# Row chunks of 1024 columns with quarter buffers, and a last chunk by row halves, in an adjacency product with residual layer norm

## The edit

A chunk has 1024 columns, so there are 8 chunks for each group and 32 in all. A load brings 1024 rows of a chunk as one 4 MB transfer: eight neighbouring rows on a partition, each a run of 4 KB; the ring still has three of them. The transposed chunk lies in four quarter buffers (column half by column parity), each single; a quarter is filled by two transposes, one for each row half, and VectorE goes through the eight transposes of a chunk in the order of TURN_ORDER. The x operand is spread anew for every chunk into one of two buffers, dropped x is kept instead, and the residual rows of x are loaded a second time. The last chunk is contracted by row halves, the first half's sums are copied and folded while the second is worked, and the last norm is shared by GpSimd and VectorE. The core of the diff:

```diff
     E = 2
+    RE = 8
     G = 4
     ROWS = N // G
     TILES = ROWS // P
-    UNITS = TILES // E
-    KC = 512
+    KC = 1024
     C = N // KC
-    BLOCKS = KC // (B * E)
-    J = KC // B
+    CHUNKS = G * C
+    BLOCKS = KC // (2 * B * E)
+    CW = KC // (P * E)
     COLS = TILES * B
-    W = N // (P * E)
-    PIECES = 4
-    WP = W // PIECES
-    STEPS = C // 2
-    WS = W // STEPS
-    HALVES = 2
-    UH = UNITS // HALVES
+    HALVES = TILES // RE
     RING = 3
     SPAN = TILES * D
     TH = TILES // 2
-    LAST = G * C * HALVES - 1
-    assert COLS == 512 and E * D == P and WS * E * D == 512 and SPAN == 2 * 512
-    adj_v = adj.rearrange("(g u p e) k -> g u p e k", u=UNITS, p=P, e=E)
-    x_v = x.rearrange("(w p e) d -> p w (e d)", p=P, e=E)
-    u_v = u.rearrange("(w p e) d -> p w (e d)", p=P, e=E)
-    out_v = out.rearrange("(w p e) d -> p w (e d)", p=P, e=E)
+    PIECE = CW * E * D
+    STAGES = 4
+    TURNS = Q * HALVES
+    LC = CHUNKS - 1
+    assert COLS == 512 and PIECE == 512 and SPAN == 2 * 512 and HALVES == 2 and TH == RE and BLOCKS == 2 * Q
+    adj_v = adj.rearrange("(g i p e) k -> g i p e k", i=HALVES, p=P, e=RE)
+    x_k = x.rearrange("(c w p e) d -> c p w (e d)", w=CW, p=P, e=E)
+    u_k = u.rearrange("(c w p e) d -> c p w (e d)", w=CW, p=P, e=E)
+    x_v = x.rearrange("(w p e) d -> p w (e d)", p=P, e=RE)
+    out_v = out.rearrange("(w p e) d -> p w (e d)", p=P, e=RE)
...
-        adj_in = sb("adj_in", [P, RING * UH, E * KC])
-        adj_t = sb("adj_t", [P, 2, J * COLS])
-        x_sb = sb("x_sb", [P, W * E * D])
-        x_rep = sb("x_rep", [P, W, Q, E * D])
-        x_drop = x_rep[:, W - WP:W, :, :].rearrange("p w q f -> p (w q f)")
+        adj_in = sb("adj_in", [P, RING, RE, KC])
+        adj_t = sb("adj_t", [P, Q, BLOCKS * COLS])
+        x_drop = sb("x_drop", [P, C, PIECE])
+        x_rep = sb("x_rep", [P, 2, Q, PIECE])
         sel = sb("sel", [P, P])
         fold = sb("fold", [P, D])
         sums = sb("sums", [P, TILES * P])
+        last_half = x_drop[:, 0:2, :].rearrange("p i f -> p (i f)")
+        x_in = sums[:, :].rearrange("p (i f) -> p i f", f=PIECE)
...
+        TURN_ORDER = ((0, 0), (1, 0), (2, 0), (0, 1), (3, 0), (1, 1), (2, 1), (3, 1))
+        def turns(n, q, i):
+            if n == LC:
+                return n * TURNS + i * Q + q + 1
+            return n * TURNS + TURN_ORDER.index((q, i)) + 1
...
-                for v in range(UH):
-                    dst = adj_in[:, (n % RING) * UH + v, :].rearrange("p (e k) -> p e k", e=E)
-                    landed = last_loaded[v] if n == LAST else adj_loaded[n % RING]
-                    sp.dma_start(dst, adj_v[g, i * UH + v, :, :, c * KC:(c + 1) * KC]).then_inc(landed, 16)
             for g in range(G):
                 for c in range(C):
                     for i in range(HALVES):
-                        load_half(g, c, i)
+                        n = (g * C + c) * HALVES + i
+                        if n >= RING:
+                            m, half = divmod(n - RING, HALVES)
+                            sp.wait_ge(turned, turns(m, Q - 1, half))
+                        sp.dma_start(adj_in[:, n % RING, :, :], adj_v[g, i, :, :, c * KC:(c + 1) * KC]).then_inc(adj_loaded[n % RING], 16)
...
+                if s >= 2:
+                    act.wait_ge(quarter_used, (s - 1) * Q)
                 for q in range(Q):
-                    nc.scalar.activation(x_rep[:, s * WS:(s + 1) * WS, q, :],
-                                         spread[q][:, :].rearrange("p (w f) -> p w f", f=E * D),
-                                         COPY).then_inc(spread_copied, 1)
+                    nc.scalar.activation(x_rep[:, s % 2, q, :], spread[q][:, :], COPY).then_inc(spread_copied, 1)
...
+            def turn(n, q, i):
+                m = n * HALVES + i
+                slot = m % RING
+                dve.wait_ge(adj_loaded[slot], (m // RING + 1) * 16)
+                if n > 0:
+                    dve.wait_ge(quarter_used, (n - 1) * Q + q + 1)
+                src = adj_in[:, slot, :, :].rearrange("p n (a k s e) -> p a e n k s", k=BLOCKS, s=B, e=E)
+                dst = adj_t[:, q, :].rearrange("p (k i n r) -> p i n k r", k=BLOCKS, i=HALVES, n=TH, r=B)
+                nc.vector.transpose(dst[:, i], src[:, q // E, q % E]).then_inc(turned, 1)
...
+            def chunk(g, c):
+                n = g * C + c
+                for turn_no, (q, i) in enumerate(TURN_ORDER):
+                    if turn_no == 3:
+                        if g == 0 and c + 1 < C:
+                            drop(c + 1)
+                        if g > 0 and c in (2, 3):
+                            row_stats(g - 1, c - 2)
+                        if g > 0 and c == 4:
+                            aggregate_stats(g - 1)
+                        if g > 0 and c == 5:
+                            add_eps(g - 1)
+                    if turn_no == 5 and g > 0 and c == 1:
+                        add_residual(g - 1)
+                    turn(n, q, i)
...
+            for g in range(G):
+                for c in range(C):
+                    if g * C + c < LC:
+                        chunk(g, c)
+            for i in range(HALVES):
+                for q in range(Q):
+                    turn(LC, q, i)
+            dve.wait_ge(h_loaded, G * 16)
+            last_rows_part(0)
+            last_rows_part(1)
...
+            def product(g, c, q, k, r, cols, start, stop):
+                half = k % 2
+                part = slice(r * B, (r + 1) * B)
+                w, kq = divmod(q // E * BLOCKS + k, Q)
+                col = (w * E + q % E) * D
+                return nc.tensor.matmul(acc[r][half * D:(half + 1) * D, cols],
+                                        x_rep[part, (g * C + c) % 2, kq, col:col + D],
+                                        adj_t[part, q, k * COLS:(k + 1) * COLS][:, cols], start=start, stop=stop)
+            def contract(g, c, q):
+                n = g * C + c
+                pe.wait_ge(turned, turns(n, q, 1))
+                if q == 0:
+                    pe.wait_ge(spread_copied, (n + 1) * Q)
+                for k in range(BLOCKS):
                     for r in range(Q):
-                        if c == 0 and j == 0 and g > 0:
+                        if c == 0 and q == 0 and k == 0 and g > 0:
                             pe.wait_ge(sums_copied, (g - 1) * Q + r + 1)
-                        part = slice(r * B, (r + 1) * B)
-                        last = nc.tensor.matmul(acc[r][half * D:(half + 1) * D, :],
-                                                x_rep[part, c * (W // C) + w, q, half * D:(half + 1) * D],
-                                                adj_t[part, c % 2, j * COLS:(j + 1) * COLS],
-                                                start=(c == 0 and j < 2), stop=(c == C - 1 and j >= J - 2))
-                last.then_inc(chunk_used, 1)
...
+                        last = product(g, c, q, k, r, slice(0, COLS), c == 0 and q == 0 and k < 2,
+                                       c == C - 1 and q == Q - 1 and k >= BLOCKS - 2)
+                last.then_inc(quarter_used, 1)
...
+            def contract_last(q, i):
+                pe.wait_ge(turned, turns(LC, q, i))
+                for k in range(BLOCKS):
+                    for r in range(Q):
+                        last = product(G - 1, C - 1, q, k, r, slice(i * COLS // 2, (i + 1) * COLS // 2),
+                                       i == 1 and q == 0 and k < 2, q == Q - 1 and k >= BLOCKS - 2)
+                last.then_inc(last_used, 1)
...
+            for g in range(G):
+                for c in range(C):
+                    n = g * C + c
+                    if n == LC:
+                        break
+                    contract(g, c, 0)
+                    contract(g, c, 1)
+                    if g > 0 and c == 1:
+                        pe.wait_ge(h_ready, 2 * g)
+                    spread_step(n + 1)
+                    contract(g, c, 2)
+                    contract(g, c, 3)
+                    if g > 0 and c == 0:
+                        fold_group(g - 1)
+            pe.wait_ge(spread_copied, CHUNKS * Q)
+            for q in range(Q):
+                contract_last(q, 0)
+            pe.wait_ge(sums_copied, G * Q)
+            fold_tiles(spread[0], sums, range(TH)).then_inc(last_agg, 1)
             for b in range(2):
-                pe.wait_ge(last_sums[0], 2 * b + 2)
-                pe.wait_ge(last_sums[1], 2 * b + 2)
-                fold_halves(b)
+                for k in range(TH // 2):
+                    n = TH + b * TH // 2 + k
+                    nc.tensor.matmul(spread[2 + b][:, k * D:(k + 1) * D], sums[:, n * P:(n + 1) * P], fold[:, :],
+                                     start=(k == 0), stop=False)
+            for q in range(Q):
+                contract_last(q, 1)
+            pe.wait_ge(last_sums, Q)
+            for b in range(2):
+                for k in range(TH // 2):
+                    n = b * TH // 2 + k
```

(271 more changed lines are left out.)

16 lines of the change are left out of this document (1 added, 15 removed).

## The program it belongs to

```python
keep = (u >= 0.1).astype(x.dtype)          # x, u: 8192 x 64, float32
x_drop = x * keep / (1.0 - 0.1)
y = x + jnp.matmul(adj, x_drop)            # adj: 8192 x 8192, float32, 268 MB
m = jnp.mean(y, axis=-1, keepdims=True)
v = jnp.var(y, axis=-1, keepdims=True)
out = (y - m) / jnp.sqrt(v + 1e-5)
```

## The kernel as it stood

| what | value |
|---|---|
| time, median of 3 (lowest to highest) | 748.01 us (747.85 to 748.11) |
| the profiled execution's own time | 750.63 us |
| its span in the trace | 748.6 us |
| PE, DVE, ACT, POOL busy | 552.2, 603.8, 25.2, 34.9 us |
| mean granted TensorE clock | 0.887 |
| moved by DMA | 275.91 MB, mean 369 GB/s |

### Profiler output for the unedited kernel

One profiled execution on the slowest core, in us unless ns is written; L12 is line 12 of the kernel. 1 busy time (PEld: TensorE's weight loads), 2 busy tenths in 40 slices (PEclk: granted clock), 3 DMA queues, 4 the chain that ended last, 5 costly groups with the idle time before them and its releaser, 6 DMA issues.

```text
span 748.6 us, 18192 instructions
## 1 busy us (share of the span) xinstructions
PE 552.2 (74%) x8512; PEld 216.1 (29%) x8512; DVE 603.8 (81%) x427; ACT 25.2 (3%) x49; POOL 34.9 (5%) x36
## 2 busy tenths in 40 slices
PE   1269788687887766867888787687779787668784
PEld 0023222232333222322244232222224332223333
DVE  1588987888879987888878988788887997788875
ACT  1011100111000000000010000000000000000000
POOL 4000000000000300000000040000000040000001
PEclk9998989899989899889899988989899888999987
DMA  9999999999999999999999999999999999999951
GB/s 292 361 387 387 387 386 387 382 379 386 386 385 385 379 388 386 386 386 383 387 386 377 383 389 387 386 381 383 386 386 386 383 379 391 387 384 386 387 203 29
DMA packets 143770, 275.91 MB, mean 369 GB/s; under 512 B 8400, under 2 KB 11472, under 8 KB 143696
## 3 DMA queue, kind: packets, MB, share of 16 engines
q1 hardware_dynamic: 139792, 268.73, 97.9%
q0 software_dynamic: 1296, 4.72, 1.9%
q10 hardware_dynamic: 2608, 1.31, 0.6%
HBM read 272.63 MB, written 2.10 MB: 367 GB/s over the span
## 4 chain that ended last, share of the span: by engine, by line
DMA 56%; DVE 27%; SPq 11%; issue 4%; PE 3%; DVEq 0%
DMA adj_in<-adj 56%; DVE adj_t L201 25%; SPq L144 11%; PE acc L315 1%; PE acc L332 1%; DVE stats L226 1%; DVE mean_var L230 0%; DVE h L286 0%; PE spread L341 0%; DVE h L220 0%; DVE sums L117 0%; DVE var_eps L244 0%; DVEq L60 0%; DVEq L197 0%; DVE var_eps L233 0%
## 5 line engine op out<-in xcount | busy, mean ns | idle before, releaser
L201 DVE STREAM_TRANSPOSE adj_t<-adj_in 128x2048 f32<-128x2048 f32 x254 | 571.7, 2290 | 119.0 <-DMA adj_in<-adj 118.9
L315 PE MATMUL acc<-adj_t,x_rep 32*64 32x512 f32 x8064 | 520.5, 668 | 169.8 <-DVE adj_t L201 169.8
L315 PEld LDWEIGHTS acc<-adj_t,x_rep 32*64 32x64 f32 x8064 | 192.9, 149 | 493.2 <-issue 276.5
L375 POOL TENSOR_TENSOR rstd<-var_eps,neg_half 128x16 f32<-128x16 f32 x3 | 8.8, 2931 | 580.6 <-DVE var_eps L233 580.6
L160 ACT ACTIVATE x_rep<-spread 128x512 f32<-128x512 f32 x32 | 16.5, 602 | 157.9 <-PE spread L300 157.9
L300 PE MATMUL spread<-x_rep,sel 32*128 32x512 f32 x64 | 10.1, 702 | 15.5 <-DVE x_rep L188 15.5
L168 ACT ACTIVATE sums<-acc 128x512 f32<-128x512 f32 x12 | 6.2, 602 | 378.4 <-PE acc L315 378.4
L341 PEld LDWEIGHTS spread<-fold,sums 128*128 128x128 f32 x128 | 14.8, 192 | 6.3 <-issue 6.3
L341 PE MATMUL spread<-fold,sums 128*128 128x64 f32 x128 | 15.7, 277 | 1.0 <-DVE sums L117 1.0
L188 DVE SCALAR_TENSOR_TENSOR x_rep<-x_rep,x_sb 128x1024 f32<-128x1024 f32 x4 | 4.8, 1194 | 14.2 <-DMA x_rep<-u 14.2
L414 POOL TENSOR_TENSOR rstd<-var_eps,neg_half 128x8 f32<-128x8 f32 x2 | 3.3, 1650 | 124.7 <-DVE var_eps L244 124.7
(11 more groups left out here) (17 smaller groups left out, 17.7 us busy)
## 6 DMA issues: line engine op xcount, KB each, us to landing
adj_in<-adj SPq DMA_DIRECT2D x512, 512.0 KB, 7.9
x_sb<-x POOLq DMA_DIRECT2D x3, 512.0 KB, 12.2
x_rep<-u POOLq DMA_DIRECT2D x3, 512.0 KB, 13.8
out<-h POOLq DMA_DIRECT2D x3, 512.0 KB, 7.3
x_sb<-x ACTq DMA_DIRECT2D x1, 512.0 KB, 5.2
x_rep<-u ACTq DMA_DIRECT2D x1, 512.0 KB, 13.0
out<-h ACTq DMA_DIRECT2D x1, 256.0 KB, 2.3
out<-h SPq DMA_DIRECT2D x1, 256.0 KB, 2.3
```

What stands on the lines that cost most here:

```text
L201: last = nc.vector.transpose(dst[:, e], src[:, e])
L315: last = nc.tensor.matmul(acc[r][half * D:(half + 1) * D, :], x_rep[part, c * (W // C) + w, q, half * D:(half + 1) * D], adj_t[part, c % 2 ...
L375: nc.gpsimd.tensor_tensor(rstd[:, :], var_eps[:, :], neg_half[:, :], ALU.pow).then_inc(rstd_ready, 1)
```

## Timing with the edit

New time over old: 0.972, so faster.

The changed kernel takes 727.38 us (median of 4, 726.80 to 728.72) against 748.06 us of the kernel before beside it (median of 4): a ratio of 0.972, 95% interval 0.970 to 0.974. It is faster, inside the range of the forecast, but by 21 us where 38 us were forecast. Its profiled execution took 727.52 us, with a span of 725.7 us at a mean granted clock of 0.911.

The account below looks back on a forecast made before the run. The load of adj was taken as the bound; 30 and 3 us saved and 5 us added put the last landing at about 686 us, and 23 us behind it summed to 709 us. Forecast 710 us, range 699 to 733.

Parts of the forecast that it names:

- some 30 us off the stream of adj: Load of adj: 4 KB packets at 170 ns replace two of 2,048 B at 178 ns, shrinking 695 us by some 30.
- 7.6 ns per packet and 0.040 ns per byte: DMA packet cost in the kernel before, estimated from q1 (83.9 ns for 1,922 B) and q10 (27.5 ns for 502 B).
- q10: DMA queue of the kernel before, read at 27.5 ns per packet of 502 B to estimate the packet cost.
- The 3 us expected from fewer packets beyond the runs of adj: Queue q1: its 8,700 packets beyond the 131,072 runs of adj become fewer, saving perhaps 3 us.
- the end behind it as 36 us: Kernel before, behind the last landing: 36 us, among them 10.1 us for the first row half and 7.0 for the second.
- four transposes, a quarter of a row half and half the epilogue, 23 us: Changed kernel's end: transposes 9.2 us, a quarter of 7.0 us, half the 14.7 us epilogue with fixed steps, some 11 us.
- the forecast landing, 686 us: End of the adj load: the last load lands at about 686 us instead of 712.
- 24 more spread steps at 1.3 us each: New PE work, about 1.3 us a step, fits below the load: 18.4 us of PE against 20.8 us a chunk.
- the strongest way to a slower kernel: PE at 21.5 us a chunk plus a 2.3 us transpose wait: about 800 us; chance of slower overall 0.09.
- The second reading of x for the residual: Load: reading x again for the residual adds 2.1 MB, 5 us.

## Looking back

### Why the prediction was right in direction and too hopeful in size

The cause of the faster time is the length of a run: 4 KB in place of 2 KB raised the rate of the load of adj from 383 to 403 GB/s. The forecast read a cost per packet from two queues of the kernel before and expected the 4 KB runs to take some 30 us off the stream of adj. That the run length sets the rate is shown: with the runs of the changed kernel cut back to 2 KB, in two transfers for each load and with everything else kept, it took 764.77 us, a ratio of 1.021 to the kernel before; with the runs left at 4 KB but each load cut into eight transfers of 512 KB it took 728.39 us, a ratio of 0.972, like the changed kernel. The rate from 6 to 680 us was 383 GB/s with 2 KB runs, in the old kernel and in the new, and 403 GB/s with 4 KB runs, whatever the transfer's size. So with 2 KB runs the rest of the change costs 15 us, and the longer runs give back 37 us of the span. Whether the cost lies in the packet itself or in the shorter piece of memory that it reads, no run separates.

The size of that step was a little low. The forecast had 7.6 ns per packet and 0.040 ns per byte. Solved from the queue of the loads of adj (q1) at the two run lengths, 2 KB and 4 KB in the changed kernel (16 x 762.8 us x 95.8% / 133,264 = 87.7 ns for 2,016 B; 16 x 725.7 us x 93.3% / 66,704 = 162.4 ns for 4,028 B) it is an estimate of 0.037 ns per byte and 13 ns per packet; in elapsed time a packet more cost 8.9 ns on its engine (37.1 us over 4,160 packets). The trace's records of single packets in that queue agree: a packet of 2 KB took 88.9 ns with the runs cut back, and one of 4 KB took 165.1 ns in the changed kernel, on average, so two short ones take 12.8 ns more than one long one. The small queue that the forecast leaned on, q10, gives its share to one digit, 0.6%, and that alone lets the intercept lie anywhere from about 4.5 to 11 ns. The 3 us expected from fewer packets beyond the runs of adj did not show: with each load cut into eight, 448 transfers and 7,168 packets more took 1.0 us more, between executions that spread by nearly 2 us.

The Trainium skill, page "DMA: Bandwidth & Descriptors", section "Why small descriptors are slow (HBM only)", states a fixed overhead of about 3 cycles per packet on a bus inside the DMA engine. The direction agrees; at the 850 MHz that the page gives for the fabric it would be an estimate of 3.5 ns, and the 8.9 ns measured here decide. The same page of the Trainium skill, section "Measured (HBM→SBUF, 128 partitions, SWDGE, issued from GpSimd)", advises to batch DMAs to at least 1 MiB. Here, with SyncE issuing and many transfers in the queue, 512 KB transfers held the same 403 GB/s as transfers of 4 MB.

The step that failed is the end. The forecast took the last landing before the change as 712 us and the end behind it as 36 us, with 10.1 us of products as the first row half and 7.0 us as the second. But 712 us was the landing of the second half of the chunk before the last, with the whole last chunk still to come: the chain of waits had turned there from the DMA to the engines. The 10.1 us are the products of that chunk before the last, and the 7.0 us hold both row halves of the last one. The last chunk's first half landed at 717.6 us, and the bytes per microsecond show the last landing near 722 us, so only 27 us stood behind it.

For the changed kernel the forecast held that the first row half of the last chunk would be contracted before the last bytes land. So it counted only four transposes, a quarter of a row half and half the epilogue, 23 us; it took 34.7 us. The half epilogue was sized right (11.0 us measured, 11 forecast). The way from the last landing to the last product was not: 23.7 us in place of 11.

Two things make it so long. In every chunk but the last a quarter can be contracted only when both row halves of it are transposed, so TensorE follows the load by most of a chunk: it began the chunk before the last at 673.9 us, just after that chunk's second half had landed, and ended it only at 691 us. By then the last bytes had landed, and it still owed the whole last chunk. And TensorE takes its work in order: the copy of the first half's sums and the folds stand between the halves, 8.1 us from 698.35 to 706.45 us. With the halves contracted back to back the products ended 8.4 us sooner, the epilogue became 5.2 us longer, and the span fell by 3.2 us. With the last chunk contracted whole the time was 728.44 us, ratio 0.973, the same as with the split. So the end grew by 8 us where the forecast had it shrink by 13 us, and 31 us of earlier landing became 23 us of span.

That the forecast landing, 686 us, came out only 5 us from the measured 691 us is in part luck: the old landing was read 10 us too early, and the saving was put at 26 us where 31 us were measured, so that the two errors partly cancel. The sum also has small slips: its own terms for the load (30 and 3 us less, 5 us more) make 28 us and not 26, and those for the end make 22 us and not 23.

What the forecast expected to stay hidden did. It put 24 more spread steps at 1.3 us each: the spread now keeps PE busy for 37.4 us in all against 10.1 us, 1.2 us a step, and the load still ran at 403 GB/s, with a busy share of the DMA engines of 1.00 or more in every 10 us from 10 to 680 us. It named as the strongest way to a slower kernel that PE would run at its pace of the end, 10.1 us for 512 columns, and stall the quarter buffers; from 6 to 680 us PE was busy for 524 us only, and VectorE waited 17 us in the whole run for TensorE to free a quarter. The second reading of x for the residual, forecast at 5 us, was not tried alone; with 2 KB runs, at the rate of the kernel before, the load ended some 6 to 9 us later than in that kernel.

### What to carry to other kernels

Where a load stream is the bound, look at bytes per packet before transfer size: here twice the run length was worth 5% of the rate, and transfers of 4 MB in place of 512 KB nothing. The end of a stream is read from the bytes that still arrive, not from the last DMA row in the chain of waits, since that chain leaves the DMA as soon as an engine is later. Before splitting the last piece of work, look at whether the engine that takes its work in order is free when the piece comes: here it was still busy with the piece before, and the copy and folds put between the parts cost what the split spared.

### What the runs showed of the hardware

In the changed kernel TensorE stands still for 2 us between the two row halves of the last chunk, while ScalarE copies the first half's sums, and then folds them. Its clock falls there (busy time by stretch):

```profile
694.00:698.00 4.00, 4.00 (x149) 3.62 (x132) 4.00 (x3) 0.00 (x0) 0.00 (x0) 1.00 0.02 4
...
698.40:700.40 2.00, 0.00 (x0) 0.00 (x0) 2.00 (x2) 2.00 (x4) 0.00 (x0) 1.00 0.00 0
700.40:706.40 6.00, 5.91 (x32) 5.84 (x32) 4.50 (x19) 0.04 (x1) 0.38 (x1) 0.61 0.00 0
706.40:709.00 2.60, 2.60 (x57) 1.73 (x64) 0.00 (x0) 0.00 (x0) 2.30 (x2) 0.59 0.00 0
709.00:712.00 3.00, 3.00 (x120) 2.48 (x112) 0.00 (x0) 0.00 (x0) 1.04 (x1) 1.00 0.03 8
```

PE was busy without a break up to 698 us at the full clock. After 2 us without work the mean is 0.61 while it folds and 0.59 as the second half begins, and then the full clock again: from 702 to 708.5 us the trace shows 0.50, the lower of the two levels (1.2 and 2.4 GHz). 57 instructions took 2.6 us where the next 120 took 3.0 us. With the halves back to back there was no pause, and the clock stayed at 1.00 up to 706 us; it fell to 0.50 only near 711 us, in the folds behind. Whether the pause or the folds bring it down, no run separates. A third of the 24 us between the last landing and the last product is this gap, and its price goes a little beyond its own length: the second row half took 8.1 us, the first 7.3 us.
